# GNN kernel, two layers: the output product split around the update's first product in even steps, and the norms of x[dst] issued after the update's evacuation

**Trace summary.** The page is one execution under the profiler, slowest core; times in us unless marked ns, Lnnn a source line. Parts: engine busy times, 40 slices in busy tenths (PEclk is TensorE's granted clock), DMA queues, the critical chain, the costliest instruction groups (busy, mean ns, idle before and its releaser), DMA issues.

```text
span 2318.6 us, 38028 instructions
## 1 busy us (share of the span) xinstructions
PE 2236.4 (96%) x11187; PEld 1453.8 (63%) x11187; DVE 1946.4 (84%) x7317; ACT 1612.5 (70%) x3093; POOL 1810.9 (78%) x1478
## 2 busy tenths in 40 slices
PE   5899999999999999999999999999989999999997
PEld 3566666666666666666666666666655555555554
DVE  7898899999999999999999999999876677676663
ACT  4787888888888888888888888888863333333332
POOL 6678778877878787887887888888647878888776
PEclk8999999999999999999999999999999999999999
DMA  5565555665665665555565465465454444444441
GB/s 166 130 168 141 164 157 159 170 167 146 181 169 138 175 167 146 169 165 159 158 171 169 142 182 169 139 177 165 114 166 141 132 133 132 137 137 127 134 140 58
DMA packets 185516, 351.17 MB, mean 151 GB/s; under 512 B 37785, under 2 KB 90791, under 8 KB 185310
## 3 DMA queue, kind: packets, MB, share of 16 engines
q1 hardware_dynamic: 131102, 245.61, 32.3%
q0 software_dynamic: 51744, 101.48, 20.4%
q10 hardware_dynamic: 2464, 1.64, 0.2%
HBM read 220.91 MB, written 129.25 MB: 151 GB/s over the span
## 4 chain that ended last, share of the span: by engine, by line
PE 79%; POOL 11%; issue 6%; DVE 2%; DMA 1%; ACT 1%; POOLq 0%; SPq 0%; ACTq 0%; DVEq 0%
PE psD L377 16%; PE psV L355 15%; PE psU L355 15%; PE psT L350 8%; PE psD L368 7%; POOL out L1016 4%; POOL room L1012 4%; PE psD L355 3%; PE psD L374 3%; PE psU L350 2%; PE psV L377 2%; PE psV L516 2%; PE psV L517 2%; PE psU L368 2%; POOL a_room L1012 1%
## 5 line engine op out<-in xcount | busy, mean ns | idle before, releaser
L569 ACT ACTIVATE room<-room,an_shift,an_rstd 128x128 f32<-128x128 f32 x1568 | 623.0, 483 | 8.9 <-DVE an_shift L746 6.3
L727 DVE BATCH_NORM_STATS2 an_stats<-room 128x6 f32<-128x128 f32 x2352 | 481.4, 277 | 6.7 <-DMA room<-x 3.3
L377 PE MATMUL psD<-W2bs,room 128*128 128x128 f32 x3136 | 402.1, 281 | 0.0
L377 PEld LDWEIGHTS psD<-W2bs,room 128*128 128x128 f32 x3136 | 364.8, 191 | 44.4 <-issue 44.4
L1012 POOL DMA_INDIRECT src_row<-row_map_scratch,srcc x196 | 289.4, 1476 | 59.7 <-issue 59.7
L1016 POOL DMA_INDIRECT row_map_scratch<-edge_row,rowidx x196 | 284.0, 1449 | 59.7 <-issue 56.4
L350 PEld LDWEIGHTS psT<-ident,room 128*128 128x128 f32 x1960 | 231.0, 142 | 149.3 <-issue 136.1
L1026 POOL TENSOR_TENSOR room<-room,free_b 128x1024 f32<-128x1024 f32 x98 | 231.9, 2366 | 112.7 <-issue 82.9
L350 PE MATMUL psT<-ident,room 128*128 128x128 f32 x1960 | 257.1, 275 | 22.7 <-ACT room L569 20.8
L559 ACT ACTIVATE room<-psT 128x1024 f32<-128x1024 f32 (+1 forms) x294 | 251.9, 875 | 10.8 <-PE psT L350 10.8
L1016 POOL DMA_INDIRECT out<-room,rowidx x196 | 206.3, 1052 | 58.2 <-issue 52.3
(11 more groups left out here) (127 smaller groups left out, 3927.0 us busy)
## 6 DMA issues: line engine op xcount, KB each, us to landing
room<-x SPq DMA_DIRECT2D x98, 512.0 KB, 4.1
room<-x POOLq DMA_DIRECT2D x98, 512.0 KB, 7.4
x_scratch<-room SPq DMA_DIRECT2D x98, 512.0 KB, 4.3
out<-room SPq DMA_DIRECT2D x98, 512.0 KB, 6.7
a_room<-edge_attr_T SPq DMA_DIRECT2D x49, 256.0 KB, 3.3
a_same<-same_scratch SPq DMA_DIRECT2D x49, 256.0 KB, 3.2
x_scratch<-a_room SPq DMA_DIRECT2D x49, 256.0 KB
room<-x_scratch SPq DMA_DIRECT2D x49, 256.0 KB, 3.6
```

The source lines that it names most:

```text
L377: last = pe.matmul(tile(ps, j), tile(part, j), weights[:, h, :], start=False, stop=(h == len(parts) - 1 and j == first + TILES - 1))
L569: last = act.activation(tile(dst, j), tile(src, j), func, bias=an.shift[r][:, c:c + 1], scale=an.rstd[r][:, c:c + 1])
L727: last = dve.bn_stats(norms.stats[b % 2][:, first + j, :], tile(src, j))
```

**Timings so far.**

| | before |
|---|---|
| time, median of 3 | 2323.06 us (2319.83 to 2323.99) |
| profiled execution, own time | 2320.45 us |
| its span | 2318.6 us |
| TensorE matmul busy | 2236.4 us (96%) |
| VectorE busy | 1946.4 us (84%) |
| GpSimd busy | 1810.9 us (78%) |
| ScalarE busy | 1612.5 us (70%) |
| granted TensorE clock, mean | 0.992 |

**Task.**

```python
h = relu(layernorm(x))
m = relu(concat([h[src], h[dst], edge_attr]) @ msg_W1 + msg_b1) @ msg_W2 + msg_b2
agg = segment_sum(m, dst)
u = relu(concat([h, agg]) @ upd_W1 + upd_b1) @ upd_W2 + upd_b2
x = x + layernorm(h + u) * gamma + beta                       # first layer
h = relu(layernorm(x))
m = relu(concat([h[src], edge_attr]) @ W1a + b1a) @ W1b + b1b
agg = segment_sum(m, dst) / max(count, 1)
x = x + relu(concat([h, agg, u_row]) @ W2a + b2a) @ W2b + b2b  # second layer
```

**Patch.** In even steps TensorE issues the second half of the output product after the update's first product: the new `output_half(p, 1)` stands directly behind `pair_product(psU, ...)` and ahead of the transposes into psT. VectorE adds that half's residual in its following odd step behind eight statistics of x[src] and x[dst] and ahead of the statistics of x1. ScalarE evacuates the update's first product before the norms of x[dst], and no longer after them.

```diff
 # TensorE
+            def output_half(p, half_):
+                biased_rows_product(psD, B2B, [n_v0T[p % 2], n_v1T[p % 2]], W2bs, TILES * half_).then_inc(N["o_ps"], 1)
...
-                    for half_ in range(2):
-                        biased_rows_product(psD, B2B, [n_v0T[p % 2], n_v1T[p % 2]], W2bs, TILES * half_).then_inc(N["o_ps"], 1)
+                    output_half(p, 0)
+                    if not even:
+                        output_half(p, 1)
                 p = s + 1
                 if pair(p):
                     pe.wait_ge(N["hT"], p + 1)
...
                     pair_product(psU, upd_W1s, 0, 0, n_hT[p % 2]).then_inc(N["u_ps"], 1)
+                p = s - 3
+                if pair(p) and even:
+                    output_half(p, 1)
 # ScalarE
                     norm(2 * e - 1, XS, TILES, a_xsn, a_xs[e % 2]).then_inc(A["xsn"], 1)
-                    if edge(e - 2):
-                        act.wait_ge(A["t"], e - 2 + 1)
-                    norm(2 * e - 1, XD, TILES, a_xdn[e % 2], a_xd[e % 4]).then_inc(A["xdn"], 1)
                 p = s + 1
                 if pair(p):
                     act.wait_ge(N["u_ps"], p + 1)
...
                     relu(n_uT[p % 2][:, :], psU[:, :], col(UPD_B1)).then_inc(N["uT"], 1)
+                e = k
+                if even and edge(e):
+                    if edge(e - 2):
+                        act.wait_ge(A["t"], e - 2 + 1)
+                    norm(2 * e - 1, XD, TILES, a_xdn[e % 2], a_xd[e % 4]).then_inc(A["xdn"], 1)
 # VectorE
+            def output_sum(p, half_):
+                dve.wait_ge(N["o_ps"], 2 * p + half_ + 1)
+                part = slice(half_ * GROUP, (half_ + 1) * GROUP)
+                out_sum = dve.tensor_tensor(n_out[p % 2][:, part], psD[:, part], n_x1[p % 4][:, part], ALU.add)
+                if half_:
+                    out_sum.then_inc(N["out"], 1)
...
-                    for half_ in range(2):
-                        dve.wait_ge(N["o_ps"], 2 * p + half_ + 1)
-                        part = slice(half_ * GROUP, (half_ + 1) * GROUP)
-                        last_out = dve.tensor_tensor(n_out[p % 2][:, part], psD[:, part], n_x1[p % 4][:, part], ALU.add)
-                    last_out.then_inc(N["out"], 1)
+                    output_sum(p, 0)
+                    if even or not edge(k + 1):
+                        output_sum(p, 1)
                 e = k + 1
                 if not even and edge(e):
                     dve.wait_ge(a_xs_in[e % 2], landed(e, 2, TILES))
                     stats(an, s, XS, TILES, a_xs[e % 2])
                     dve.wait_ge(a_xd_in[e % 4], landed(e, 4, TILES))
                     last = stats(an, s, XD, TILES, a_xd[e % 4])
+                    if pair(s - 4):
+                        output_sum(s - 4, 1)
```

**Predicted.** TensorE was taken to bound the pipeline of steps. The gap alone, 49 even steps times 0.38 us, gives 19 us, less 1 us for filling and new small waits: predicted 2305 us, range 2298 to 2321.

**Effect.** Faster: a run takes 1.0% less time than it did.

| | before | after |
|---|---|---|
| time, median | 2319.83 us (5 runs, 2318.13 to 2323.99) | 2296.24 us (5 runs, 2293.91 to 2299.22) |
| ratio, 95% interval | | 0.9896 [0.9885, 0.9906] |
| profiled execution, own time | 2320.45 us | 2297.68 us |
| its span | 2318.6 us | 2295.8 us |

The kernel is 1.04% faster, some 24 us. The median of before is lower here than the 2323.06 us that stood ahead of the prediction, since two more runs of it were added.

What follows compares the result with a forecast made beforehand.

Steps and rivals of the forecast that it cites:

- its one listed gap: TensorE, 200 to 1700 us, before the transposes into psU: 20.3 us in 44 even steps, 0.46 us each.
- hold the evacuation back equally: ScalarE's evacuation of psU, 1004.23: the update's first product ends at 1004.19, ScalarE's norms at 1004.21; the change moves both.
- end well before TensorE wants psU: Evacuation of psU after the change: starts after an earlier product, passes four norms of 0.40 us, ends near 1003.8.
- the size of the gap: TensorE's idling before the transposes into psU: 49 even steps times 0.38 us, 19 us to be won.
- The 1 us that was taken off: Deduction from the 19 us won, for filling and for new small waits: 1 us.
- The risk that the prediction named: Late gathers delay statistics, then the sum, then TensorE: 0.8 us per even step, 39 us, 2343 us; slower 0.10.
- fit by a few tenths: New waits: norms end near 1005.4, needed about 1005.6; second half's sum ends near 1005.5, psD product starts near 1006.0.

**Why the prediction was right in its mechanism and too small in its size.**

The main cause, shown: TensorE stalled in each even step ahead of the transposes into psU, because ScalarE evacuated that tile late, held there both by TensorE's product into it and by its own norms of x[dst]. The change moves both out of the way, and the typical pair of steps, one even and one odd, goes from 34.23 to 33.66 us. With ScalarE's order put back and the rest of the change kept the pair is 34.08 us and the kernel 0.27% faster than before; with ScalarE's order alone it is 35.31 us and the kernel 1.96% slower; with both it is 1.04% faster. The effects don't add.

- That TensorE bounds the pipeline, and that its one listed gap is what the change removes: right. One extra small product per even step, placed in the gap, left the kernel before at 34.23 us a pair (ratio 0.9993) and took the changed one, where there is no gap left, from 33.66 to 34.12 us.
- That TensorE's product and ScalarE's norms hold the evacuation back equally: right within 0.15 us. With the product moved and the norms left where they were, that much came; the other 0.42 us needed the norms moved as well.
- That the evacuation would then end well before TensorE wants psU: right. It ends at 1058.97, and the transposes into psU start at 1060.20.
- The step that failed is the size of the gap: "The sum is the gap alone: 49 even steps times 0.38 us are 19 us". 0.38 us is the idle time from the modelled end of one matmul to the start of the next. From start to start the transposes ahead of the gap take 1.41 us before and 0.87 us after, a stall of 0.54 us, and the psD product behind it follows 0.03 us sooner. The term measured 0.57 us a pair; 49 times that would be 28 us, against 19 forecast. That the gap was longer than listed is shown in the kernel before as well: the extra product, at least 0.42 us of TensorE work, fitted into it for nothing. The same sum taken from the total in the list of waits, 20.3 us in 44 steps, would have been nearer, 22.6 us, but by luck: that total holds two longer gaps near the start, of 2.9 and 1.6 us.
- The 1 us that was taken off for filling and for new small waits was too little: 5.5 us of 26.8 were given back in the profiled execution, 3.3 of them in four pairs of steps and 2.2 in the first eight.
- The risk that the prediction named (gathers land late, the statistics wait, and the sum behind them holds TensorE, 39 us in all) is real, and its price was far too high: 0.16 to 1.17 us in four of the 39 pairs behind the first eight, and not 0.8 us in each. With both halves' sums ahead of the statistics, as before, no such pair is in the trace, and the kernel took 2297.16 us, the same within its interval.
- The norms of x[dst] and the second half's sum were said to fit by a few tenths. They do in the typical step: the norms end at 1060.51, while the four transposes of x[src] that go before them, about 0.44 us long, start at 1060.20; the second sum ends at 1060.85, and the psD product starts at 1061.08.
- Of the 8.8 us between 2305 and 2296.24 us, 3.2 are the reference: the median of before was 2323.06 us and is 2319.83 us with the added runs. That is the scatter of single executions; further ones of the same kernel had medians of 2321.86, 2322.32 and 2323.87 us. The other 5.5 us are the gain, 23.6 against 18 forecast: 9 more from the gap, less 4.5 more given back, and 1 us that is not resolved.

**What to carry to other kernels.**

Size a TensorE stall from start to start, against the same instructions where nothing holds them, and not by the listed idle time: the ends are modelled and neighbours overlap, and here 0.38 us was listed where 0.57 was to be had. Before moving one thing out of the way, look at what else ends at the same moment; two chains with equal ends have to go together, and half of such a change can cost more than the whole brings (here 46 us against 24). A result that the bottleneck engine needs shouldn't be put behind work that waits for a DMA, even where the sums say that it fits in the usual step.

**What the runs showed of the hardware.**

At a granted clock of 1.00 (200 to 1700 us), a bf16 product of 3x128 weights over 512 columns, listed with 0.38 us, is followed by the start of the next product after 0.31 us. Eight float32 transposes of 128x128 are listed with 1.04 us, and the next instruction starts 0.87 us after the first of them, or 0.97 us where it is such a bf16 product. The same 0.10 us shows behind one half of the output product without its bias (1.89 and 1.98 us) and behind the update's first product (1.72 and 1.82 us), all medians from start to start. The typical pair of steps repeats to 0.01 us over dozens of steps in each trace, so that differences of 0.05 us a pair can be read from one profile, where whole executions of one kernel differ by 4 to 9 us.
